# The quantisation step of layer 3's softmax weights: a factor of the sums, or a second factor of the roundings

### What is the reference?

```python
def _fq(x, delta, zp, n_bits):
    xi = _round_ste(x / delta) + zp
    xq = jnp.clip(xi, 0.0, 2.0 ** n_bits - 1.0)
    return (xq - zp) * delta

def _attn(x, ctx, wq, wk, wv, wo, bo, dq, dk, dv, dw):
    ...
    sim = jnp.einsum('bhid,bhjd->bhij', _fq(q, dq, 128.0, 8), _fq(k, dk, 128.0, 8)) * SCALE
    attn = jax.nn.softmax(sim, axis=-1)
    out = jnp.einsum('bhij,bhjd->bhid', _fq(attn, dw, 0.0, 8), _fq(v, dv, 128.0, 8))
    ...
```

### What was edited?

In both attentions the sums of exponentials are no longer multiplied with the step ahead of the reciprocal. Instead the rounding multiplies with the step's reciprocal, a column of `sders`: on GpSimd as second operand of the same instruction in place of the constant 0.0, on ScalarE as the scale of the activation.

```diff
                     for j in range(2):
                         c = 2 * (n % 8) + j
                         pool.tensor_scalar(t_rows[n % TURNING][:, j, :], e_ring[n % len(e_ring)][:, j, :],
-                                          stats[:, 2, c:c + 1], 0.0, ALU.mult, ALU.add).then_inc(S("ints.rounded"), 1)
+                                          stats[:, 2, c:c + 1], sders[:, DW1:DW1 + 1], ALU.mult, ALU.mult
+                                           ).then_inc(S("ints.rounded"), 1)
...
-                    act.activation(flat_rows[i % len(flat_rows)][:, 0:FLAT], flat_e[i % len(flat_e)], ACT.Identity
-                                   ).then_inc(S("cross.rounded"), 1)
+                    act.activation(flat_rows[i % len(flat_rows)][:, 0:FLAT], flat_e[i % len(flat_e)], ACT.Identity,
+                                   scale=sders[:, DW2:DW2 + 1]).then_inc(S("cross.rounded"), 1)
...
                 def recips(i):
                     dve.wait_ge(S("cross.exp"), i + 1)
                     then(dve.tensor_reduce(cr_sum[:, i % 4, :], by_head(flat_e[i % len(flat_e)]), AX, ALU.add))
-                    then(dve.tensor_tensor(cr_sum[:, i % 4, :], cr_sum[:, i % 4, :], sc(DW2).broadcast_to([P, H]), ALU.mult))
                     dve.reciprocal(cr_rec[:, i % 4, :], cr_sum[:, i % 4, :]).then_inc(S("cross.recip"), 1)
...
                 def recips(m):
                     s, r = (stats[:, k, 4 * (m % 4):4 * (m % 4) + 4] for k in (3, 2))
                     dve.wait_ge(S("ints.exp"), 4 * (m + 1))
-                    then(dve.tensor_tensor(s, s, sc(DW1).broadcast_to([P, 4]), ALU.mult))
                     dve.reciprocal(r, s).then_inc(S("ints.recip"), 1)
```

### Where does the old version spend its time?

The page is one execution under the profiler, slowest core; times in us unless marked ns, Lnnn a source line. Parts: engine busy times, 40 slices in busy tenths (PEclk is TensorE's granted clock), DMA queues, the critical chain, the costliest instruction groups (busy, mean ns, idle before and its releaser), DMA issues.

```text
span 546.5 us, 8014 instructions
## 1 busy us (share of the span) xinstructions
PE 397.7 (73%) x2721; PEld 205.4 (38%) x2721; DVE 367.9 (67%) x816; ACT 247.0 (45%) x481; POOL 239.0 (44%) x378
## 2 busy tenths in 40 slices
PE   5769868865878899998989782566665665532697
PEld 2524645443433533434243550222232222221546
DVE  1652765464899811427675459999989898989542
ACT  2101443422300266671526426899977793334441
POOL 4007023355500144541401314999978896435420
PEclk9856985997899999999999995555555556665599
DMA  9400000000000000000000001788886578113301
GB/s 258 153 1 0 4 1 1 1 0 0 2 1 1 0 1 2 2 1 1 0 2 1 0 2 29 132 149 139 161 127 117 115 138 133 25 28 69 72 2 38
DMA packets 88975, 26.09 MB, mean 48 GB/s; under 512 B 81061, under 2 KB 88167, under 8 KB 88935
## 3 DMA queue, kind: packets, MB, share of 16 engines
q1 hardware_dynamic: 88935, 25.58, 24.2%
HBM read 5.61 MB, written 0.52 MB: 11 GB/s over the span
## 4 chain that ended last, share of the span: by engine, by line
PE 38%; DVE 32%; POOL 19%; issue 6%; ACT 2%; DMA 2%; POOLq 0%; DVEq 0%; ACTq 0%
POOL k_stack L566 13%; DVE k_stack L2005 8%; PE ps L827 5%; PE ps L842 4%; POOL stats L557 3%; PE ps L628 3%; PE ps L729 3%; DVE stats L2085 3%; PE ps L739 2%; DVE xh L1557 2%; DVE cr_max L1795 2%; DVE st L1548 2%; DVE cr_sum L1809 2%; PE ps L620 2%; PE ps L763 2%
## 5 line engine op out<-in xcount | busy, mean ns | idle before, releaser
L2085 DVE TENSOR_REDUCE stats<-ps 128x2 f32<-128x1024 f32 x64 | 77.6, 1212 | 2.4 <-PE ps L1250 2.0
L1513 ACT ACTIVATE e_buf<-ps,stats,sders 128x512 f32<-128x512 f32 x88 | 67.7, 774 | 18.3 <-POOL stats L557 18.3
L1270 PE MATMUL ps<-k_stack,q_stack 128*32 128x128 bf16 x512 | 38.4, 305 | 41.1 <-DVE k_stack L2098 41.1
L566 POOL TENSOR_SCALAR k_stack<-e_buf,stats 128x512 int16<-128x512 f32 x88 | 62.9, 727 | 2.1 <-DVE stats L2092 1.5
L1391 ACT ACTIVATE e_buf<-ps 128x1024 f32<-128x1024 f32 (+3 forms) x44 | 28.2, 710 | 58.5 <-PE ps L827 58.5
L1270 PEld LDWEIGHTS ps<-k_stack,q_stack 128*32 128x32 bf16 x512 | 22.1, 128 | 70.7 <-DVE k_stack L2098 68.6
L422 POOL TENSOR_SCALAR_AFFINE_SELECT e_buf<-e_buf 128x256 f32<-128x256 f32 x44 | 17.7, 411 | 67.3 <-ACT e_buf L1391 66.6
L2005 DVE TENSOR_REDUCE k_stack<-ps 128x4 f32<-128x1024 f32 (+3 forms) x32 | 45.0, 1478 | 2.5 <-PE ps L786 2.5
L1250 PE MATMUL ps<-q_stack 32*128 32x512 bf16 x128 | 37.8, 591 | 12.2 <-ACT e_buf L1513 8.7
L474 POOL TENSOR_SCALAR rstd<-mv 128x4 f32<-128x4 f32 x18 | 4.1, 230 | 96.4 <-DVE mv L1551 93.4
L827 PE MATMUL ps<-k_stack,q_stack 32*128 32x512 f32 (+3 forms) x256 | 34.7, 478 | 0.6 <-ACT e_buf L1391 0.4
(11 more groups left out here) (270 smaller groups left out, 876.6 us busy)
## 6 DMA issues: line engine op xcount, KB each, us to landing
wsq<-in_squares SPq DMA_DIRECT2D x3, 384.0 KB, 5.6
k_stack<-k_stack SPq DMA_TRANSPOSE x64, 3.1
spread<-in_spread SPq DMA_DIRECT2D x1, 896.0 KB, 6.7
x<-in_x SPq DMA_DIRECT2D x1, 512.0 KB, 4.9
l_w<-in_L_xattn_W_ff SPq DMA_DIRECT2D x2, 256.0 KB, 6.7
l_w<-in_L_xattn_fc_w SPq DMA_DIRECT2D x2, 256.0 KB, 7.5
l_w<-in_L_xattn_ff_w SPq DMA_DIRECT2D x1, 512.0 KB, 8.3
out<-x SPq DMA_DIRECT2D x2, 256.0 KB, 2.3
```

The lines of the kernel that those rows point to most:

```text
L566: pool.tensor_scalar(t_rows[n % TURNING][:, j, :], e_ring[n % len(e_ring)][:, j, :], stats[:, 2, c:c + 1], 0.0, ALU.mult, ALU.add).then_in ...
L1270: mm = pe.matmul(ps[BAND * band:BAND * (band + 1), 7, qb * P:(qb + 1) * P], v_band[:, kb, b, V * band + v, :], t_keys[n % len(t_keys)][:, ...
L1513: act.activation(e_ring[n % len(e_ring)][:, j, :], ps[:, 2 * (n % 3) + j, :], ACT.Exp, bias=stats[:, 1, c:c + 1], scale=sders[:, 8:9], acc ...
L2085: dve.tensor_reduce(stats[:, 0, c:c + 2], ps[:, 2 * (n % 3):2 * (n % 3) + 2, :], AX, ALU.max, negate=True).then_inc(S("ints.nm"), 1)
```

### What were the times without the change?

| | before |
|---|---|
| time, median of 3 runs | 548.42 us |
| profiled execution: its time / its span | 548.17 us / 546.5 us |
| busy: PE / DVE / ACT / POOL | 397.7 / 367.9 / 247.0 / 239.0 us |
| chain that ended last: PE / DVE / POOL / issue | 38% / 32% / 19% / 6% |
| share of L566 (POOL, the first attention's rounding) in the chain | 13% |
| L566: 88 + 40 instructions, mean | 727 ns and 717 ns |
| L557: 64 instructions, mean | 369 ns |

### Did it help?

The kernel now needs 0.96% more time.

The kernel takes 553.92 us after the change (median of 8 runs), beside 548.43 us before (8 runs in the same comparison); the ratio is 1.0096, 95% interval [1.0072, 1.012], so it is slower by about 5.3 us (3.9 to 6.6).

The account below looks back on a forecast made before the run. GpSimd was taken to carry the chain through most of the first attention, VectorE the second: 548.4 + 5.9 - 1.0 - 1.8 = 551.5 us, taken as 551.2 for the shared port, between 547.6 and 554.6.

Parts of the forecast that it names:

- Step 1: First attention, where GpSimd carries the chain (some 76 us): the column costs 69 ns for each of 86 roundings, 5.9 us more.
- Step 2: First attention: removing VectorE's 0.44 us product, mostly a wait, gives slack that GpSimd's 3.54 us period does not need.
- small allowance for a freed port: The lifted product also leaves the SBUF port both engines seem to share: 551.2 us taken instead of 551.5.
- Step 3: First attention, first 24 us and 405 to 434 us: VectorE sets the pace, the surcharge hides, perhaps 1 us returns.
- Step 4: Second attention: eight products of 248 ns on average leave VectorE's unbroken sequence, 2.0 us in all; about 1.8 us return.
- The rival: First attention: the second column's reading hides behind the rounding before, costing nothing; kernel ends at 545.4 us; faster given 0.17.

### Why was the prediction right in direction and too small?

**The main cause.** The slowdown is the second column that GpSimd reads in each of the 128 roundings of the first attention, where GpSimd sets the pace for most of the time. With the column alone put in, VectorE's product left where it was, the kernel took 554.97 us (ratio 1.0122 [1.0084, 1.0159]); with the product alone taken away and a constant in place of the column it took 546.7 us (0.993 [0.9904, 0.9955]); the change as a whole has 1.0096 [1.0072, 1.012].

The traces say where. The table gives the time from GpSimd's scaling of one pair's maxima to that of a later pair, read from the starts of these scalings in each timeline, pairs counted from 0; the column "to the end" runs from the last scaling to the end of the last rounding. Each row is one execution; two executions with the same first attention differ by 0.41 us in the sum (the rows "after" and "first attention alone changed") and by 0.16 us (before, and the kernel with the second attention alone changed, 130.37 us).

| us | pairs 0 to 12 | 12 to 40 | 40 to 54 | 54 to 63 | to the end | sum |
|---|---|---|---|---|---|---|
| before | 24.37 | 49.64 | 33.60 | 16.13 | 6.47 | 130.21 |
| product away, constant | 23.50 | 49.47 | 31.67 | 16.16 | 6.30 | 127.10 |
| column, product kept | 25.86 | 54.40 | 33.05 | 17.66 | 7.06 | 138.03 |
| first attention alone changed | 24.85 | 53.86 | 32.47 | 17.58 | 7.10 | 135.86 |
| after (both) | 24.92 | 54.08 | 32.50 | 17.65 | 7.12 | 136.27 |
| after minus before | +0.55 | +4.44 | -1.10 | +1.52 | +0.65 | +6.06 |

**Step 1: GpSimd carries the chain, and its second column counts in full there.** The mechanism was right, its price a little low. The forecast was 5.9 us, from 86 roundings at 69 ns each, the difference between two forms that the kernel had already. (The two stretches that it named, 352 to 404.91 and 434 to 458.05 us, come to 77 us and not 76, so 87 roundings and 6.0 us.) In the stretches where GpSimd sets the pace (pairs 12 to 40, 54 to 63 and the end) the change costs 4.44 + 1.52 + 0.65 = 6.61 us. They hold 82 roundings, and one rounding grew by 78 ns (689 to 767 ns at the median) where the smaller shape had 69 ns; 82 times 78 ns is 6.4 us.

**Step 2: taking away VectorE's product does nothing for GpSimd's period.** Right. With the product away and a constant in the rounding, two pairs took 3.53 us against 3.54 us before. The product's 0.44 us (at 369.13 us in the kernel before) was mostly a wait for a rounding. Timeline of the kernel before, the two roundings that were running then, and a product that met none:

```profile
368.20 1.36 POOL L566 TENSOR_SCALAR k_stack<-t_buf,stats 128x512 int16<-128x512 f32 x2
...
430.24 0.15 DVE L2091 TENSOR_TENSOR stats<-stats,scalars 128x4 f32<-128x4 f32 x1
```

The wait only moved: now the clip of a transposed tile, which stood behind the product, waits in the same way, its mean going from 436 ns to 590 ns with the constant and to 702 ns after the change. The forecast's small allowance for a freed port (551.5 to 551.2 us) had no ground in this period. The Trainium skill, "SBUF — State Buffer", section "Who interferes with whom", says that a GpSimd instruction that reads SBUF and a VectorE instruction with two SBUF inputs, or in a mode that uses two ports, exclude each other for a whole instruction. The trace agrees for both VectorE instructions here: the product of 0.44 us ended 0.01 us after the rounding that had been running, and the clips of 0.79 and 0.88 us end 0.28 us after theirs.

**Step 3: where VectorE sets the pace, the surcharge hides, and 1.0 us comes back.** This step failed in part: 0.55 us came back (pairs 0 to 12 and 40 to 54: 0.55 - 1.10 us), and both halves of it were mis-sized. Taking the product away is worth more there than forecast: with a constant in the rounding these stretches shorten by 0.87 + 1.93 = 2.80 us. But the column takes most of it back, since the surcharge does not hide: put on top of that, it costs 1.42 + 0.83 = 2.25 us in the same stretches. In pairs 40 to 54 it does hide while the product stays (with the column alone the stretch is 0.55 us shorter than before), and it is felt once the product is gone (0.83 us); in pairs 0 to 12 it never hid (1.49 us with the product, 1.42 us without). Two lines of the timeline before bear on this:

```profile
348.19 1.44 POOL L566 TENSOR_SCALAR k_stack<-e_buf,stats 128x512 int16<-128x512 f32 x2 [0.23 <-DVE stats L2092]
...
405.51 0.69 DVE L1593 TENSOR_TENSOR x<-ps,x 128x512 f32<-128x512 f32 x1 [2.09 <-PE ps L763]
```

In pairs 0 to 12 VectorE was called the pace, but from 344 us on GpSimd stands idle for only some 0.22 us in two pairs, waiting for the reciprocals, and works for the rest, so a longer rounding counts there too. In pairs 40 to 54 it is not VectorE's extra work alone that holds GpSimd up: at the first long wait VectorE itself stands 2.09 us for a product of TensorE (1.76 us after the change). That the column is felt in pairs 40 to 54 once VectorE is faster fits a pace set by both engines in turn; it rests on one execution of each kernel.

**Step 4: the second attention gives 1.8 us back.** Mis-sized against the kernel before: the traces show 0.93 us, from the end of the last rounding to the start of the last clip (459.35 to 515.26 us before, 473.23 to 528.21 us after: 55.91 and 54.98 us). With the second attention's change put in alone the ratio was 0.9996 [0.9971, 1.0021], which does not resolve it. Beside the kernel in which the first attention alone is changed, the same stretch gives 1.61 us back (56.59 against 54.98 us), close to the forecast: that kernel loses 0.68 us in its unchanged second attention. VectorE's products do leave its sequence: timeline of the kernel after, reciprocals of three successive row tiles,

```profile
503.35 0.25 DVE L1811 RECIPROCAL cr_rec<-cr_sum 128x16 f32<-128x16 f32 x1
...
508.40 0.25 DVE L1811 RECIPROCAL cr_rec<-cr_sum 128x16 f32<-128x16 f32 x1
...
513.46 0.25 DVE L1811 RECIPROCAL cr_rec<-cr_sum 128x16 f32<-128x16 f32 x1
```

come every 5.05 us, where they came every 5.26 us before. Part of the gain is lost again at one wait. Timeline of the kernel before, and then of the kernel after, at the first clip of a transposed tile (L1817):

```profile
480.12 0.43 DVE L1817 TENSOR_SCALAR k_stack<-q_stack 128x1280 bf16<-128x1280 int16 x1
480.28 2.36 POOL L587 TENSOR_TENSOR e_buf<-e_buf,cr_rec 128x1232 f32<-128x1232 f32 x1 [2.61 <-DVE cr_rec L1811]
480.47 0.74 DVE L1665 TENSOR_SCALAR ta<-ps,sders 128x512 f32<-128x512 f32 x1
...
481.24 1.69 DVE L1666 TENSOR_SCALAR ta<-ta 128x512 f32<-128x512 f32 x1
```

```profile
493.32 2.25 POOL L588 TENSOR_TENSOR e_buf<-e_buf,cr_rec 128x1232 f32<-128x1232 f32 x1 [2.40 <-DVE cr_rec L1811]
494.09 1.82 DVE L1817 TENSOR_SCALAR k_stack<-q_stack 128x1280 bf16<-128x1280 int16 x1 [0.85 <-DMA q_stack<-q_stack]
...
495.83 0.74 DVE L1666 TENSOR_SCALAR ta<-ps,sders 128x512 f32<-128x512 f32 x1
496.61 0.43 DVE L1667 TENSOR_SCALAR ta<-ta 128x512 f32<-128x512 f32 x1
```

Before, VectorE was late enough to find the tile landed; it clipped, and the following work waited for GpSimd's scaling. After, VectorE is ready before the transposing DMA has landed, waits 0.85 us for it, and the clip waits for GpSimd instead, with all that follows behind it. From the reciprocal ahead of the clip to the next tile's reciprocal it takes 503.35 - 492.99 = 10.36 us, against 489.46 - 479.95 = 9.51 us before: 0.85 us lost at one place. The product's leaving is not needed for it. With the first attention alone changed, VectorE is ready for this clip as late as before (6.47 us after ScalarE's rounding of the tile began, 6.45 us before), but the tile lands later still. Timeline of that kernel:

```profile
491.45 2.47 DVE L1817 TENSOR_SCALAR k_stack<-q_stack 128x1280 bf16<-128x1280 int16 x1 [0.21 <-DMA q_stack<-q_stack]
```

There the same stretch takes 501.56 - 490.99 = 10.57 us, and as long in the kernel that takes the first attention's product away and has a constant in the rounding. A few tenths of a microsecond between a DMA's landing and VectorE decide whether this clip meets GpSimd's scaling; why the DMA lands later in some kernels stays open.

**The sum.** Forecast: 5.9 - 1.0 - 1.8 = +3.1 us. In the traces: 6.61 - 0.55 - 0.93 = +5.13 us. By the runs: about 5.3 us (3.9 to 6.6). The two profiled executions differ by 561.21 - 548.17 = 13.04 us, of which 7.82 us lie ahead of the first attention and 5.13 us in the two attentions, so that 0.09 us is left for the rest. The direction and the cause were right, and the range held the time, near its upper end; the cost was underrated by 0.7 us, and the two gains were overrated by 0.45 and 0.9 us. The rival, that the second column would hide behind the rounding before it and the kernel end at 545.4 us, is out: the roundings stand back to back, and each grew by 78 ns.

### What carries over to other kernels?

Moving a factor from a small instruction into a large one's spare operand is free only where the spare operand is: on GpSimd a column in place of a constant cost 78 ns for each of 128 instructions (10.0 us of work), more than the 32 small products on another engine that it saved (0.15 us each without their waits). Where the value is known when the kernel is built, a constant operand keeps the gain without the price (0.993 against 1.0096 here, though the kernel with the constant had its second attention left as before). When a change speeds up one engine and slows another, each stretch has to be judged with both parts in place, and a wait on a shared port is best taken as something that moves to the next instruction, not as time that the removed instruction gives back.

### What did the runs show that was not expected?

Gains and costs did not add. The column alone costs 7.82 us in the first attention and the product alone gives 3.11 us, together +4.71 us, but the change has +6.06 us (138.03, 127.10 and 136.27 against 130.21 us). With the column in place a faster VectorE is worth 1.76 us instead of 3.11 us, which fits a GpSimd that then sets the pace more of the time.

ScalarE paid for its column too. Line view of ScalarE's rounding in the kernel after (ns min/median/max):

```profile
L1426 ACT ACTIVATE q_stack<-e_buf,sders x5: 1304/1307/1322, 492.9 to 523.4; 128x1232 int16<-128x1232 f32 x5
```

Before, the same line had a median of 1,214 ns, so the scale column costs 93 ns. The 93 ns do not show in the row tiles' 5.05 us, which are 0.21 us shorter than before. The Trainium skill, "ScalarE: Activation LUTs", section "What ACT_TABLE_LOAD costs", gives about 93 ns for each per-partition operand of an activation; the trace agrees, with 1,307 - 1,214 = 93 ns.
